# CIN and tower kernel: second store ahead of the fields, two banks for layer 1's output and one for layer 0's, sums over d later, batch-major tower, no dummy matmuls

## What was changed

- Loads: SyncE issues store(0), x_u and x_v of batch 0 (x_v in two halves), store(1), the first half of the fields of batch 0, the first half of W1, the second half of the fields, the second half of W1, then layer 0's rows of batch 1. Before, W1 came whole ahead of all of these, and the fields of batch 0 behind layer 0's rows of batch 1.
- W1 is split into its high and low parts in halves: ScalarE takes the first half ahead of its first work on batch 0, VectorE ahead of its first product; the second halves come in batch 0's slots.
- Order in batch 0: layer 1's first four slots come ahead of layer 0 of batch 1; the hidden rows are spread right after layer 0 of batch 0.
- Banks: p_out1 has two banks, in turn by batch, and p_out0 one. Layer 0 of the next batch waits until both readers of p_out0 are through. Activations on layer outputs and the sums over d come some slots later (for layer 1 a whole batch later).
- In the last batch slots 3 and 6 have their low part made by VectorE.
- Tower: direct sums are moved by ScalarE into feat_d, 64 partitions, with the 16 dense rows below them, so that a matmul for each of the four output tiles of layer one takes both. Layer two has the batch on its output partitions (one bank, 128 x 256), with its bias added by a matmul of ones; layer three is one VectorE instruction with accumulation, and a matmul with the identity turns its column into a row.
- The 14 dummy matmuls are gone.

The diff, without declarations, renamed banks in the activations, and the host's packing:

```diff
@@ -52,15 +52,17 @@
 NZ = 6
-WHO_FIRST = {-1: "NN", 0: "NNNVNNVNNV", 1: "NNNVNGGNGG", T - 1: "--GNGGNGGN"}
+WHO_FIRST = {-1: "NN", 0: "NNNVNNVNNV", 1: "NNNVNGGNGG", T - 1: "--GVGGVGGV"}
 WHO = "GNGGVGNGGN"
-WARM = 14
 def slots_of(t):
     if t < 0:
         return [0, 1]
+    if t == 0:
+        return [2, 3, 4, 5, 0, 1, 6, 7, 8, 9]
     if t == T - 1:
...
@@ -168,27 +169,32 @@
-        wt1a, wt1b = top[:, at_top["wt1a"]].rearrange("p (e n) -> p e n", e=2), top[:, at_top["wt1b"]]
+        wt1a, wt1b = top[0:H + DENSE, at_top["wt1a"]], top[:, at_top["wt1b"]]
-        top_dense = sb("top_dense", [DENSE, sum(PACK_DENSE.values())])
-        at_dense = columns(PACK_DENSE)
+        feat_d = sb("feat_d", [H + DENSE, T // 2, 2, RB])
-        h2 = sb("h2", [P, H2 // P, BC])
-        y = sb("y", [1, BC])
+        h2 = sb("h2", [P, H2])
+        ones = sb("ones", [P, BC])
+        y = sb("y", [P, 1])
+        y_row = sb("y_row", [1, BC])
-        p_out0 = ps("p_out0", [P, 2, C])
-        p_out1 = ps("p_out1", [P, C])
+        p_out0 = ps("p_out0", [P, C])
+        p_out1 = ps("p_out1", [P, 2, C])
-        w1_loaded = sem("w1_loaded")
+        v_first = sem("v_first")
+        w1_high = sem("w1_high")
+        w1_ready = sem("w1_ready")
+        w1_loaded = [sem(f"w1_loaded{i}") for i in range(2)]
...
@@ -235,15 +244,21 @@
             return pair[:, :, :] if in_psum(g) else z[:, g % NZ, :, :]
-        def top_bank(n):
-            return [pair[:, 0], pair[:, 1], p_out0[:, 0], p_out0[:, 1], u_ps, hid_ps[:, 0], hid_ps[:, 1]][n][:, 0:BC]
+        def h1_bank(k):
+            return [pair[:, 0, 0:BC], pair[:, 1, 0:BC], p_out0[:, 0:BC], p_out1[:, T % 2, 0:BC]][k]
+        h2_bank = u_ps[:, 0:H2]
         @block.sync
         def _(sp):
             sp.dma_start(ids_sb[:, :, :], ids.rearrange("n p f -> p n f")).then_inc(ids_loaded, 16)
             sp.dma_start(c0[:, :], pack0).then_inc(pack0_loaded, 16)
             sp.dma_start(w0_parts, pack_w0).then_inc(w0_loaded, 16)
-            sp.dma_start(w1_t[:, :, :].rearrange("p j o -> p (j o)"), w1).then_inc(w1_loaded, 16)
+            def load_w1(i):
+                n = W1_TILES // 2
+                sp.dma_start(w1_t[:, i * n:(i + 1) * n, :].rearrange("p j o -> p (j o)"),
+                             w1[:, i * n * O:(i + 1) * n * O]).then_inc(w1_loaded[i], 16)
             def store_rows(t):
...
@@ -263,12 +278,20 @@
                                  ap=[[C, F], [0, SH], [1, W0_TILES * C]])
+                if t == 0:
+                    for i in range(2):
+                        half = bass.AP(tensor=x_rows.tensor, offset=(BEFORE + 2 * i) * C,
+                                       ap=[[C, F], [0, SH], [1, 2 * C]])
+                        sp.dma_start(x_v[:, 0, 2 * i:2 * i + 2, :].rearrange("p k c -> p (k c)"),
+                                     half).then_inc(v_loaded[0] if i else v_first, 16)
+                    return
                 sp.dma_start(x_v[:, t % 2, :, :].rearrange("p k c -> p (k c)"), v_rows).then_inc(v_loaded[t % 2], 16)
-            def load_fields(t):
+            def load_fields(t, halves=(0, 1)):
                 if t < 2:
                     sp.wait_ge(x_stored[t], 48)
-                for i in range(2):
+                for i in halves:
                     if t >= 2:
...
@@ -281,8 +304,11 @@
             store_rows(1)
+            load_fields(0, [0])
+            load_w1(0)
+            load_fields(0, [1])
+            load_w1(1)
             load_layer0(1)
-            load_fields(0)
             store_rows(2)
...
@@ -323,8 +350,11 @@
             nc.scalar.copy(w0_hi[:, :, :], w0_t[:, :, :]).then_inc(w_high, 1)
-            act.wait_ge(w1_loaded, 16)
-            nc.scalar.copy(w1_hi[:, :, :], w1_t[:, :, :]).then_inc(w_high, 1)
+            def w1_high_part(i):
+                act.wait_ge(w1_loaded[i], 16)
+                half = slice(i * W1_TILES // 2, (i + 1) * W1_TILES // 2)
+                nc.scalar.copy(w1_hi[:, half, :], w1_t[:, half, :]).then_inc(w1_high, 1)
             def copy_u(t):
...
@@ -367,16 +397,27 @@
                     nc.scalar.copy(z_hi[:, g % NZ, :, :], product_of(g)).then_inc(zh_ready, 1)
+            w1_high_part(0)
             copy_u(0)
             square_high(0)
             square_masked(0)
-            copy_u(1)
+            def move_direct():
+                act.wait_ge(direct_added, T // 2)
+                for e, rows in ((0, slice(H, P)), (1, slice(0, H))):
+                    nc.scalar.copy(feat_d[0:H, :, e, :], feat0[rows, :, :]).then_inc(direct_moved, 1)
             for t in range(T):
                 if t == 0:
                     relu_hidden(0)
                     relu_direct(0)
+                    w1_high_part(1)
                 for s in slots_of(t):
                     high_part(AT[t, s])
+                    if t == 0 and s == 4:
+                        copy_u(1)
+                    if t == T - 1 and s == 5:
+                        move_direct()
                     if t + 1 < T:
...
@@ -384,23 +425,19 @@
                             relu_hidden(t + 1)
-                        if s == 7:
+                        if s == 9:
                             relu_direct(t + 1)
-                    if s == 4 and t >= 1:
+                    if s == (7 if t == T - 1 else 9) and t >= 1:
                         relu_out1(t - 1)
-                    if s == 8 and t + 2 < T:
+                    if s == 7 and t + 2 < T:
                         copy_u(t + 2)
             relu_out1(T - 1)
-            done = 0
-            for width, h, bias in ((H1, h1, bt1), (H2, h2, bt2)):
-                for k in range(width // P):
-                    done += 1
-                    act.wait_ge(top_mm, done)
-                    nc.scalar.activation(h[:, k, :], top_bank(done - 1), ACT.Relu,
-                                         bias=bias[:, k:k + 1]).then_inc(top_act, 1)
-            act.wait_ge(top_mm, done + 1)
-            nc.scalar.copy(y[:, :], top_bank(done)[0:1, :]).then_inc(top_act, 1)
+            for k in range(H1 // P):
+                act.wait_ge(top_mm, k + 1)
+                nc.scalar.activation(h1[:, k, :], h1_bank(k), ACT.Relu, bias=bt1[:, k:k + 1]).then_inc(top_act, 1)
+            act.wait_ge(top_mm, H1 // P + 2)
+            nc.scalar.copy(y_row[:, :], hid_ps[0:1, 0, 0:BC]).then_inc(top_act, 1)
         @block.vector
...
@@ -416,8 +453,12 @@
             nc.vector.tensor_tensor(w0_lo[:, :, :], w0_t[:, :, :], w0_hi[:, :, :], ALU.subtract).then_inc(w_ready, 1)
-            dve.wait_ge(w_high, 3)
-            nc.vector.tensor_tensor(w1_lo[:, :, :], w1_t[:, :, :], w1_hi[:, :, :], ALU.subtract).then_inc(w_ready, 1)
+            def w1_low_part(i):
+                dve.wait_ge(w1_high, i + 1)
+                half = slice(i * W1_TILES // 2, (i + 1) * W1_TILES // 2)
+                nc.vector.tensor_tensor(w1_lo[:, half, :], w1_t[:, half, :], w1_hi[:, half, :],
+                                        ALU.subtract).then_inc(w1_ready, 1)
             def squares(t):
...
@@ -466,9 +510,11 @@
                 sum_over_d(feat1[:, t, :], rel1[:, t % 2, :], rel1_added)
+            w1_low_part(0)
             multiply(0)
             multiply(1)
             squares(0)
+            hidden_low(0)
             for t in range(T):
...
@@ -476,32 +522,36 @@
                         low_part(g - LOW_LAG)
-                    if s == 1 and t == 0:
-                        hidden_low(0)
+                    if s == 3 and t == 0:
+                        w1_low_part(1)
                     if t + 1 < T:
-                        if s == 3:
+                        if s == (6 if t == 0 else 3):
                             squares(t + 1)
-                        if s == 7:
+                        if s == (9 if t == 0 else 7):
                             hidden_low(t + 1)
-                    if s == 5 and t >= 1:
+                    if s == (3 if t == T - 1 else 1) and t >= 2:
+                        add_rel1(t - 2)
+                    if s == 9 and t == T - 1:
                         add_rel1(t - 1)
-                    if s == 9 and t % 2 == 0 and t + 1 < T:
+                    if s == 2 and t % 2 == 1:
                         add_direct(t // 2)
             for g in range(len(SEQ) - LOW_LAG, len(SEQ)):
                 low_part(g)
+            nc.vector.memset(ones[:, :], 1.0).then_inc(ones_ready, 1)
             add_rel1(T - 1)
+            dve.wait_ge(top_mm, H1 // P + 1)
+            nc.vector.scalar_tensor_tensor(h2[:, :], h2_bank, 0.0, wt3, ALU.max, ALU.mult,
+                                           accum_out=y[:, :]).then_inc(y_ready, 1)
         @block.tensor
         def _(pe):
-            pe.wait_ge(w_high, 2)
-            for _ in range(WARM):
-                nc.tensor.matmul(p_out1[:, :], w0_hi[:, 0, :], w0_hi[:, :, :].rearrange("p j o -> p (j o)"),
-                                 start=True, stop=True)
-            pe.wait_ge(w_ready, 2)
+            pe.wait_ge(w_ready, 1)
```

(103 more changed lines are left out.)

## The program it belongs to

```python
e = stack([tbl_f[ids[:, f]] for f in range(32)], axis=1)        # 1024 x 32 x 64
def cin_layer(h, x0, W, b):                                      # a 1x1 convolution of all pair products
    z = einsum('bhd,bmd->bhmd', h, x0).reshape(bsz, H * M, d)
    return relu(einsum('bcd,oc->bod', z, W) + b[None, :, None])
out0 = cin_layer(e, e, W0, b0)                                   # 128 outputs from 32 x 32 products
direct1 = cin_layer(out0[:, :64], e, W1, b1)                     # 128 outputs from 64 x 32 products
z = sum(concatenate([out0[:, 64:], direct1], axis=1), axis=-1)   # 192 features, summed over d
h = concatenate([z, dense_ctx], axis=1)                          # + 16 dense
h = maximum(h @ W_top1 + b_top1, 0)                              # 512
h = maximum(h @ W_top2 + b_top2, 0)                              # 256
y = h @ W_top3                                                   # 1024 x 1
```

## Baseline

| what | value |
|---|---|
| time, median of 3 (lowest to highest) | 319.32 us (316.82 to 319.36) |
| the profiled execution: time / span of its slowest core | 320.8 / 319.3 us |
| spans of cores 0 to 7 | 316.4, 319.3, 309.9, 316.2, 309.5, 312.9, 309.9, 312.1 us |
| busy: TensorE, VectorE, GpSimd, ScalarE | 281.6, 244.7, 239.3, 169.5 us |
| TensorE busy in 0 to 50 us | 19.7 us |
| TensorE busy in 100 to 250 us | 148.4 of 150 us |
| TensorE busy in 304.8 to 319.4 us | 12.4 us |
| DMA bytes | 60.6 MB, mean 190 GB/s |

### Its profile

The page is one execution under the profiler, slowest core; times in us unless marked ns, Lnnn a source line. Parts: engine busy times, 40 slices in busy tenths (PEclk is TensorE's granted clock), DMA queues, the critical chain, the costliest instruction groups (busy, mean ns, idle before and its releaser), DMA issues.

```text
span 319.3 us, 4072 instructions; the slowest of 8 cores (309.5 to 319.3 us)
## 1 busy us (share of the span) xinstructions
PE 281.6 (88%) x970; PEld 184.7 (58%) x970; DVE 244.7 (77%) x239; ACT 169.5 (53%) x211; POOL 239.3 (75%) x124
## 2 busy tenths in 40 slices
PE   0717608998999999999999999999999999998997
PEld 0503204555676666666666666666666666665676
DVE  1323129998999999999999999999999999997200
ACT  1313004337757575758585848484848484834203
POOL 3877750027999797979898989898989898989600
PEclk9967767999999999999999999999999999999985
DMA  6559991473869995859596849594958495300000
GB/s 165 139 162 343 289 280 45 172 269 147 294 149 280 341 281 165 275 148 290 162 276 140 294 147 303 147 297 151 293 137 307 130 298 144 123 0 0 4 0 0
DMA packets 14874, 60.56 MB, mean 190 GB/s; under 512 B 2545, under 2 KB 5746, under 8 KB 8450
## 3 DMA queue, kind: packets, MB, share of 16 engines
q1 hardware_dynamic: 13826, 59.23, 58.6%
q0 software_dynamic: 1024, 1.05, 2.1%
HBM read 58.70 MB, written 1.57 MB: 189 GB/s over the span
## 4 chain that ended last, share of the span: by engine, by line
PE 76%; issue 13%; DVE 6%; DMA 2%; POOL 1%; ACT 1%; SPq 0%; DVEq 0%; ACTq 0%; POOLq 0%
PE p_out L542 68%; PE hid_ps L513 3%; DVE z L444 2%; DMA z<-pack_w 2%; POOL z_lo L317 1%; PE p_out L504 1%; DVE pair L444 1%; DVE z_lo L450 1%; DVE w_lo L420 1%; PE u_ps L586 1%; PE p_out L576 1%; DVE hid_r L455 0%; DVE sq_r L425 0%; PE hid_ps L586 0%; ACT hid_r L350 0%
## 5 line engine op out<-in xcount | busy, mean ns | idle before, releaser
L317 POOL TENSOR_TENSOR z_lo<-z,z_hi 128x1024 fp32r<-128x1024 f32 x87 | 206.2, 2405 | 49.1 <-ACT z_hi L368 48.8
L444 DVE TENSOR_TENSOR z<-x_f,hid_ps 128x1024 f32<-128x1024 f32 x111 | 131.7, 1213 | 13.0 <-issue 12.5
L368 ACT CAST z_hi<-z 128x1024 fp32r<-128x1024 f32 x87 | 91.4, 1051 | 68.2 <-DVE z L444 66.9
L542 PE MATMUL p_out<-z,w_t 128*128 128x512 f32 x224 | 110.5, 621 | 10.0 <-issue 10.0
L542 PE MATMUL p_out<-z_hi,w_hi 128*128 128x512 f32 x208 | 94.7, 455 | 1.1 <-ACT rel L362 1.1
L542 PE MATMUL p_out<-z_hi,w_lo 128*128 128x512 f32 x208 | 82.2, 395 | 0.0
L542 PEld LDWEIGHTS p_out<-z,w_t 128*128 128x128 f32 x224 | 44.4, 199 | 47.8 <-issue 43.5
L542 PE MATMUL p_out<-z_lo,w_hi 128*128 128x512 f32 x208 | 65.2, 395 | 0.6 <-POOL z_lo L317 0.6
L542 PEld LDWEIGHTS p_out<-z_hi,w_hi 128*128 128x128 f32 x208 | 39.2, 189 | 19.5 <-issue 12.9
L444 DVE TENSOR_TENSOR z<-x_v,u_ps 128x1024 f32<-128x1024 f32 x32 | 37.6, 1217 | 16.5 <-issue 6.8
L542 PEld LDWEIGHTS p_out<-z_hi,w_lo 128*128 128x128 f32 x208 | 39.2, 188 | 15.2 <-issue 7.4
(11 more groups left out here) (51 smaller groups left out, 119.5 us busy)
## 6 DMA issues: line engine op xcount, KB each, us to landing
x_f<-x_rows SPq DMA_DIRECT2D x32, 1024.0 KB
x_v<-x_rows SPq DMA_DIRECT2D x16, 1024.0 KB
x_u<-x_rows SPq DMA_DIRECT2D x16, 256.0 KB
top<-pack_top SPq DMA_DIRECT2D x1, 1284.0 KB, 12.1
w_t<-w SPq DMA_DIRECT2D x1, 1024.0 KB
x_rows<-emb SPq DMA_DIRECT2D x16, 64.0 KB
z<-pack_w SPq DMA_DIRECT2D x1, 512.0 KB, 5.1
emb<-table,row_sb POOLq DMA_INDIRECT x32
```

The costliest lines, as they stand in the source:

```text
L317: pool.tensor_tensor(z_lo[:, buf, :, :], z[:, buf, :, :], z_hi[:, buf, :, :], ALU.subtract).then_inc(zl_pool, 1)
L368: nc.scalar.copy(z_hi[:, g % NZ, :, :], product_of(g)).then_inc(zh_ready, 1)
L444: nc.vector.tensor_tensor(dst, rows, other.unsqueeze(1).to_broadcast([P, 2 * n, C]), ALU.mult).then_inc(z_ready, 1)
L542: last = nc.tensor.matmul(dst, w, x, start=(first and i == 0), stop=(ends and i == len(work) - 1))
```

## Timing with the edit

The edit saved 3.5% of the run time.

The changed kernel takes 306.99 us (median of 4, 305.88 to 307.79); the kernel before took 319.34 us beside it. The ratio is 0.965, 95% interval 0.957 to 0.973: faster by 3.5%. The spans of the eight cores are now 301.5 to 305.1 us.

The account below looks back on a forecast made before the run. It took TensorE, busy nearly all the time in the middle, as the bound, so only the two ends could move: 319.3 - 4 (end) - 4 (start) = 311 us, given as 313.5 with some spread left, range 306 to 321 us.

Parts of the forecast that it names:

- In the middle TensorE is busy for nearly all of the time: Middle batches: TensorE is nearly always busy, so time can only move at the two ends.
- the bank and the later sums: Extra bank and shifted sums over d: they should remove at most a microsecond of waits.
- The change leaves the matmuls as they are: Middle: the change leaves TensorE's matmuls there as they are.
- The end gets 4 us shorter: Tower: new first layer of 4.5 us saves 7.8 - 4.5 = 3.3 us, with one activation less 4 us in all.
- The wait for the fields goes, and one for W1's late half comes in its place: Start: fields load earlier, W1's half lands at 27 us, first product at 29, TensorE on the fields at 41.5.
- The way to the other side: Start: W1's half lands near 40 us, layer 0 starts there, kernel takes 324 us; slower by over 1%: chance 0.18.
- The slowest core gains 4 us at the start, the quick ones lose 6, and the spread shrinks: Start: an equivalent of 45.5 us on every core, against 49.5 on the slowest core and 39.3 on core 4.
- The total: Whole kernel, slowest core: 319.3 - 4 - 4 = 311 us, given as 313.5 us with some spread left.

## Looking back

### Why the time fell by 3.5%, and where the prediction was right and wrong

Two causes share the gain about equally: the new tower (6.7 of the 14.2 us by which the slowest core's span shrank) and the middle with its last batches (7.2 us). The start brought the slowest core 0.3 us.

The tower put alone on the kernel before brought the median from 322.3 to 313.2 us, 2.4% by the ratio. On the slowest core the old tower took 13.06 us and the new one takes 6.39. At a clock of 1.00 the old one takes 9.28 us (core 2), so 2.9 us are work saved, and 3.8 us are the granted clock, which fell to 0.50 (1.2 GHz) during a layer of matmuls with 16 rows, 64 columns and 8 columns, though TensorE was busy there without a gap, and stays at 1.00 (2.4 GHz) during the new ones of 128 and 256 columns. That the tower's matmuls decide it is shown; that their width does is likely, and was not tested by itself. The Trainium skill, "TensorE: Matmul & The Clock Gate", section "What's actually happening", says that the array's clock is halved unless the engine has been kept active; the trace agrees on the two levels, and shows beside it that a busy TensorE is not enough.

In the middle the pace went from 16.04 to 15.62 us for a batch, 4.6 us over eleven; another 2.6 us came in the last two batches. VectorE set the old pace: 14.9 us of work a batch and 1.0 us of waits for ScalarE, once in each batch for layer 1's activation and once in every second for the copy of x_u. With both of ScalarE's instructions put back to their old places on the changed kernel a batch took 16.4 us and the kernel 317.0 us (some 0.3 us a batch of that is a wait for TensorE that the kernel before doesn't have); with the first alone, 15.62 us and 309.7 us. The changed kernel puts both of them, and the sums that wait for them, where nobody waits; by the program, the second bank for layer 1 is what lets its activation stand a whole batch later, but no run took the bank away.

Point by point:

- In the middle TensorE is busy for nearly all of the time, so the time can only move at the two ends, and the bank and the later sums take away a microsecond at most: wrong, and this is the step that failed. Measured 4.6 us over eleven batches and 2.6 us in the last two. It was read from TensorE's busy time, 148.4 of 150 us, as if an engine that is busy for 99% could not be held up. The late VectorE cost 2.7% of a batch, and TensorE's busy time showed only a part of it: over 160 us it had 570 pieces in 158.3 us of busy time, and 585 in 160.0 after the change. The Trainium skill, "Perfetto Trace Analysis", section "Identifying the Most-Contended Engine", calls the busy time of matmuls a poor measure of how close TensorE is to its limit and judges it by its share of the peak rate and by its weight loads. These were busy for 106.4 of 160 us and VectorE for 149.0, so weight loads name VectorE, and for the kernel before the trace agrees; in the changed kernel they would name VectorE again (154.4 against 109.8), where it is TensorE that no longer waits.
- The change leaves the matmuls as they are: wrong for three slots of the last batch, full fp32 before and split now, about 1.0 us.
- The end gets 4 us shorter: right way, the size is off. Measured 6.7 us on the slowest core. The work saved was 2.9 us at full clock, for 4 forecast (3.3 and one activation); the 3.8 us of the clock were left out. The 0.45 us for a matmul of 128 columns that priced the new tower was itself a value at half clock: the new one runs four such matmuls in 0.89 us, 0.22 each, and four of 256 columns in 1.97 us, 0.49 each.
- The wait for the fields goes, and one for W1's late half comes in its place: right. The half was expected at 27 us, and ScalarE's cast of it began at 25.5 to 29.7; layer 0's first product was expected at 29 and came at 27.8 to 32.0; TensorE was on the fields at 38.4 to 43.0 us (41.5 forecast). The way to the other side, W1's half landing near 40 us, was taken by no core.
- The slowest core gains 4 us at the start, the quick ones lose 6, and the spread shrinks: the spread did shrink and the quick cores did lose, but the gain of the slowest core didn't come. By the fifth batch's squares the slowest core had gained 0.3 us and the median of the cores had lost 2.6; the spread of the spans shrank from 9.8 to 3.6 us. With W1 first, cores 0 to 3 end some 8 us earlier, which is what the late half costs there.
- The total: the sum was 311 us, given as 313.5 for a spread left between cores, and the kernel takes 306.99. That these lie close is in part luck, as the sum left out the gain of the middle and of the clock, and had a gain at the start that did not come. With the measured stretches it is 311 - 2.7 (end) - 7.2 (middle) + 3.7 (start) = 304.8 us, beside a span of 305.1.

### What to carry to other kernels

Ask for each engine near 90% whether its busy time and its waits add up to the whole period: one that never waits for the busiest engine sets the pace, whatever its share, and a single instruction one slot too early in its queue then costs in every pass. Taking such a wait away counts only if no other takes its place. Write a short tail of few, wide matmuls: here the narrow ones cost 2.9 us in work and 3.8 us in clock. Before a load moves behind another, look at who stands in order ahead of everything else and waits for it.

### What was not expected of the hardware

- The granted clock fell during the old tower on seven of eight cores, down to 0.50, with TensorE busy for 12.5 of 13.1 us, and on none with the new tower, in the changed kernel or alone. The kernels with the old tower and other slots showed the same on six and on seven of eight.
- A granted clock of 1.00 in the profile isn't always one. In the changed kernel core 0 shows 1.00 for 32.8 to 38.4 us, but eight pieces of layer 0, from 32.87 us on, took 6.32 us, 0.79 each, against 1.88 us for four, 0.47 each, later on. The trace's records of the clock begin only near the end of these, so ahead of them the duration of a matmul tells the level.
- The 14 dummy matmuls of the kernel before brought nothing to the first real ones. They ended 7.9 us ahead of layer 0's first eight pieces, and these took 6.38 us behind them (core 1) and take 6.32 us without:
```profile
22.89 6.38 PE L542 MATMUL p_out<-z,w_t 128*128 128x512 f32 x8 [7.92 <-issue]
```
```profile
32.87 6.32 PE L594 MATMUL p_out<-z,w_t 128*128 128x512 f32 x8 [32.87 <-issue]
```
- With W1 loaded first, the cores of one die ended 8 us ahead of those of the other in the profiled execution; the cause is open.
